# Carrying the gated residual sum and the gate in the sorted rows, and writing the output from the expert stage

## The chip, the cores and the metric

The kernel runs on one core of one Trainium2 chip. The metric is device time in microseconds (us): 1386.12 us, the median of 3 runs of the kernel before (1385.27 to 1390.16).

## The reference

Input x has 32 batches of 256 tokens of 128 features. A modulation gives six vectors a batch (sa, ca, ga, sb, cb, gb). What matters here is the second half, with x after the first half:

```python
h = _layernorm(x) * (1 + cb) + sb
r = h + mla_attention(rmsnorm(h))          # the inner residual
y = moe(rmsnorm(r))                        # 4 experts, one per token (argmax)
x = x + gb * (r + y)
```

So the output row of a token is (x + gb r) + gb y, where gb is one vector per batch, and y comes from the one expert that the token's logits choose.

## The kernel before, in words

The program is written out engine by engine with semaphores; `turns` (line 632) runs a body with a lag for each step, some turns unrolled, the others in a hardware loop. It has five parts.

1. Set-up and the first half (`linear_attention`), up to about 442 us.
2. **The batch stage** (`body` on each engine, 32 batches, a software pipeline over 8 lags, NORM to ROUTE; a turn has 8 slots). A turn works on attention scores of one batch, and on projections, norms and routing of others. In slot 2 VectorE adds the attention's output to `r_res` (`r_ready`, L1400). In slot 3 GpSimd makes `la_rs`; in slot 4 it waits for exponentials, masks them (`keys_after_queries`, L1037), makes `s2r` (`rstd`, L1027 and L1030) and adds the rotated halves (`rotated`, L1045). VectorE waits for `s2r` in slot 5 (L1374, L1376), ScalarE for the rotated sum (L1129). In slot 6 GpSimd scatters the batch's 256 rows, 129 numbers each (the normed row and the token's number), with two indirect DMAs (L1084) into `rows_dram`, sorted by expert.
3. **The plan** (L1441 to L1461): VectorE counts the rows of the experts and makes `table` (expert and first row of each of 68 tiles of 128 rows); GpSimd scatters filler rows behind each expert's rows (L1091).
4. **The expert stage** (`tile_body`, 68 tiles of one expert each). SyncE loads a tile's rows (L989) three turns ahead. VectorE copies the expert's two weight matrices and biases to fixed places (L1469, L1470; L1481, L1482), each pair after a register read of `table` (`values_load`, L914), and the token numbers (L1476). TensorE transposes the rows (L1716), computes the hidden layer (L1736, L1739) and the output (L1724, L1726). ScalarE copies the output from PSUM (L1208, `ys_ready`), and GpSimd scatters it by token number into `y_dram` (L1100).
5. **The last stage** (`out_body`, 16 turns of 2 batches): SyncE loads `y_dram` back and the gates, VectorE computes (y + r) * gb + x with three operations (L1494, L1497, L1502), and SyncE stores `out` (L1008).

SyncE's queue carries every plain DMA in program order, GpSimd's queue the indirect ones. Within an engine the order is as the code has it: `tile_body` on VectorE is, before:

```python
dve.tensor_copy(w1_now[n.par][:, :], w1[:, bass.ds(e_hid * HID, HID)]).then_inc(S["hidden_set"], 1)
dve.tensor_copy(b1_now[n.par][:, :], bias3[:, bass.ds(e_hid * HID, HID)]).then_inc(S["hidden_set"], 1)
...
dve.tensor_copy(to[n.c % 4][:, :], xs[n.c % 4][:, D:D + 1]).then_inc(S["to_ready"], 1)
...
dve.tensor_copy(w2_now[n.par][:, :, :], w2[:, bass.ds(e_out * HT, HT), :]).then_inc(S["output_set"], 1)
dve.tensor_copy(b2_now[n.par][:, :], bias3[:, bass.ds(e_out * D + NE * HID, D)])\
```

## Time and profile before

| | |
|---|---|
| median of 3 runs | 1386.12 us (1385.27 to 1390.16) |
| the profiled execution | 1385.11 us, its span 1383.3 us |
| TensorE busy | 1080.0 us (78%) |
| VectorE busy | 1035.6 us (75%) |
| ScalarE busy | 624.7 us (45%) |
| GpSimd busy | 625.0 us (45%) |
| DMA packets | 112770, 92.43 MB |

The span is what the profiler sees of one execution; the execution's own time has 1.8 us more around it. The 40 slices of the profile page are 34.6 us each: the batch stage fills slices 14 to 33, the expert stage most of 35 to 38, the last stage the last slice and a third. A share of busy time is a mean over these stages, so each stage is read by itself.

### The profile page before, as it was taken

To read this page: it belongs to the slowest core of one execution; us is meant where nothing else is said; L and a number is where in the kernel's file an instruction comes from. 1 tells how busy PE (TensorE), PEld (TensorE's weight loads), DVE (VectorE), ACT (ScalarE), POOL (GpSimd) and SP (SyncE) were. 2 spreads that over 40 slices of the span, in tenths; PEclk is the share of its full clock that TensorE was granted. 3 is DMA by queue.
4 is the path that set the end of the run, shared out by engine and by line. 5 is a ranking of instruction groups with operands and counts; after the bars stand their busy time and mean duration, and the time that the engine had idled before them with its cause. 6 is when DMAs were issued, how large, how long until landed. Compare 5 with 4: busy or idle time off the path is not lost.

```text
span 1383.3 us, 34129 instructions
## 1 busy us (share of the span) xinstructions
PE 1080.0 (78%) x9664; PEld 769.9 (56%) x9664; DVE 1035.6 (75%) x2752; ACT 624.7 (45%) x1489; POOL 625.0 (45%) x896
## 2 busy tenths in 40 slices
PE   3768888888884379888888888888888873999950
PEld 1456455554643246656555565655565652999950
DVE  2858787787874379988988988988989853555547
ACT  2423544545441126555555555555555551444420
POOL 0522222122223436666666666666666543344420
PEclk9979999999996579999999999999999985999985
DMA  7100000000000354334334434434434400121138
GB/s 216 34 5 5 8 4 8 4 8 4 8 4 4 67 113 103 89 88 103 93 88 101 95 85 100 92 87 98 97 92 90 89 12 27 53 59 57 55 97 236
DMA packets 112770, 92.43 MB, mean 67 GB/s; under 512 B 12739, under 2 KB 104547, under 8 KB 109318
## 3 DMA queue, kind: packets, MB, share of 16 engines
q1 hardware_dynamic: 108358, 82.75, 25.4%
q0 software_dynamic: 4352, 8.96, 2.0%
q8 instruction: 28, 0.46, 0.1%
q14 instruction: 32, 0.26, 0.1%
HBM read 51.44 MB, written 39.44 MB: 66 GB/s over the span
## 4 chain that ended last, share of the span: by engine, by line
PE 23%; DVE 20%; issue 12%; ACT 4%; DMA 3%; POOL 3%; DVEq 1%; ACTq 0%; SPq 0%; POOLq 0%
PE PS L1739 5%; PE PS L1726 5%; DVE nm L1249 4%; DVE a L1407 2%; PE PS L1551 2%; ACT pexp L1117 2%; PE PS L1668 2%; DVE rt L1267 1%; PE PS L1576 1%; DMA o_sb<-y_dram 1%; PE PS L1736 1%; PE PS L1515 1%; PE PS L1571 1%; PE PS L1669 1%; DVE xn L1353 1%
## 5 line engine op out<-in xcount | busy, mean ns | idle before, releaser
L1249 DVE TENSOR_REDUCE nm<-PS 128x2 f32<-128x512 f32 (+1 forms) x384 | 255.0, 683 | 37.4 <-PE PS L1576 27.1
L1117 ACT ACTIVATE pexp<-PS 128x512 f32<-128x512 f32 x384 | 215.1, 596 | 141.3 <-PE PS L1528 95.1
L1037 POOL TENSOR_SCALAR_AFFINE_SELECT pexp<-pexp 128x512 f32<-128x512 f32 x256 | 167.4, 654 | 158.7 <-ACT pexp L1117 158.1
L1551 PE MATMUL PS<-pexp,v 128*32 128x256 f32 (+1 forms) x2048 | 111.1, 335 | 1.0 <-ACT o_sb L1123 0.6
L1100 POOL DMA_INDIRECT y_dram<-rt,to x68 | 65.3, 961 | 102.1 <-ACT rt L1208 81.8
L1576 PE MATMUL PS<-ks,qs 128*128 128x256 bf16 x512 | 97.7, 273 | 0.0
L1571 PE MATMUL PS<-above_sb,ident_b 128*128 128x256 bf16 x256 | 71.4, 279 | 27.0 <-DVE nm L1249 22.7
L564 PE MATMUL PS<-qg_bd,kg 128*128 128x512 f32 x128 | 59.4, 607 | 26.9 <-DVE sg L429 25.1
L1528 PE MATMUL PS<-qs,ks 128*128 128x256 bf16 x512 | 79.9, 277 | 0.2 <-DMA qs<-negmax_dram 0.2
L221 POOL TENSOR_SCALAR ln_ve<-ln_mv 128x4 f32<-128x4 f32 x16 | 3.7, 230 | 168.8 <-DVE ln_mv L367 168.8
L1551 PEld LDWEIGHTS PS<-pexp,v 128*32 128x32 f32 x2048 | 54.0, 110 | 45.5 <-issue 20.2
L1739 PE MATMUL PS<-pexp 128*128 128x128 f32 x544 | 76.9, 285 | 0.0
L1726 PE MATMUL PS<-o_sb,pexp 128*128 128x128 f32 x544 | 75.3, 281 | 0.0
L1084 POOL DMA_INDIRECT rows_dram<-a,row_at x64 | 64.7, 1011 | 20.3 <-issue 16.8
L237 POOL TENSOR_TENSOR x_res<-x_res,yg 128x512 f32 (+1 forms) x16 | 20.3, 1268 | 108.7 <-DVE yg L403 108.7
L1515 PE MATMUL PS<-ident_sb,a 128*128 128x128 f32 x128 | 28.4, 305 | 52.5 <-DVE a L1407 41.2
L1213 ACT ACTIVATE pexp<-PS 128x512 f32<-128x512 f32 x68 | 40.6, 598 | 59.8 <-PE PS L1739 34.8
L1739 PEld LDWEIGHTS PS<-pexp 128*128 128x128 f32 x544 | 67.5, 195 | 0.0
L550 PE MATMUL PS<-wvg,hT 128*128 128x512 f32 x128 | 59.1, 604 | 9.7 <-DVE og L472 9.7
L1726 PEld LDWEIGHTS PS<-o_sb,pexp 128*128 128x128 f32 x544 | 66.2, 192 | 0.5
L1469 DVE COPY pexp<-w 128x512 f32 x68 | 29.2, 430 | 46.9 <-PE PS L1739 25.5
L319 ACT ACTIVATE sq<-PS 128x1024 f32<-128x1024 f32 x16 | 16.4, 1025 | 104.5 <-PE PS L593 104.5
(236 smaller groups left out, 2937.4 us busy)
## 6 DMA issues: line engine op xcount, KB each, us to landing
parts_dram<-parts SPq DMA_DIRECT2D x64, 192.0 KB, 2.1
qs<-parts_dram SPq DMA_DIRECT2D x32, 384.0 KB
ks<-parts_dram SPq DMA_DIRECT2D x32, 384.0 KB
parts_dram<-parts SPq DMA_DIRECT2D x64, 128.0 KB, 1.8
pexp<-rows_dram SPq DMA_DIRECT2D x68, 64.5 KB, 1.8
mod_bc<-rowmod_dram SPq DMA_DIRECT2D x32, 128.0 KB, 3.0
parts_dram<-parts SPq DMA_DIRECT2D x64, 64.0 KB, 1.5
o_sb<-y_dram SPq DMA_DIRECT2D x16, 256.0 KB, 4.1
```

The costliest lines, as they stand in the source:

```text
L564: pe.matmul(PS[:, 4 + j, :], kg[:, j * P:(j + 1) * P], qg_bd[:, j, :, :].rearrange("p h t -> p (h t)"), start=True, stop=True).then_inc(S[ ...
L1037: pool.affine_select(out=buf, in_=buf, compare_op=ALU.is_ge, fill=0.0, base=0, pattern=[[0, 4], [1, P]], channel_multiplier=-1).then_inc(S ...
L1084: pool.indirect_dma_start(rows_dram[:, :], bass.IndirectOffsetOnAxis(row_at[:, t:t + 1], 0), a2[s.par][:, t, :], None).then_inc(rows_out, 16)
L1100: pool.indirect_dma_start(y_dram[:, :], bass.IndirectOffsetOnAxis(to[n.c % 4][:, 0:1], 0), ys[n.c % 4][:, :], None).then_inc(y_out[n.c % 4 ...
L1117: act.activation(pexp[:, hg % 2, x * 512:(x + 1) * 512], PS[:, PB[g % 2], :], ACT.Exp, scale=float(MD) ** -0.5).then_inc(S["prob_ready"], 1)
L1249: dve.tensor_reduce(to, PS[:, XB[g % 2], :].rearrange("p (h k) -> p h k", h=heads), AX.X, ALU.max, negate=True)\
L1528: mm = pe.matmul(bank[:, c * T:(c + 1) * T], k[:, 4 * hg + 2 * x + c, 0:P], q[:, 4 * hg + 2 * x + c, :], start=True, stop=True)
L1551: mm = pe.matmul(PS[32 * c:32 * c + 32, OB, o], v1[s.par][:, kt, rd, e, c, :], pexp[:, hg % 2, pr], start=(kt == 0 and e == 0), stop=(kt = ...
L1571: pe.matmul(bank.rearrange("p (h k) -> p h k", h=2)[:, :, P:2 * P], ident_b[:, :], above[:, :].unsqueeze(1).broadcast_to([P, 2, P]), start ...
L1576: mm = pe.matmul(bank[:, c * T:(c + 1) * T], q[:, h, P:2 * P], k[:, h, :], start=False, stop=True, skip_group_check=True)
L1726: mm = pe.matmul(bank, hidT[n.par][:, m, :], w2_now[n.par][:, m, :], start=False, stop=(m == HT - 1))
L1739: mm = pe.matmul(PS[:, HB[n.par], m * P:(m + 1) * P], w1_now[n.par][:, m * P:(m + 1) * P], xsT[n.par][:, :], start=False, stop=True, skip_ ...
```

## The change

The sorted row grows from 129 to 385 numbers (`ROW`): the normed row, the token number, the sum x + gb r (from `RES`) and gb (from `GB`).

- Batch stage: SyncE loads the batch's gate into the row buffer `a2` (128 KB, a turn ahead). GpSimd, in slot 3 ahead of `keys_after_queries` of slot 4, multiplies `r_res` by the gate and adds `x_res` (two operations on 128x256). The indirect DMAs then write rows of 1540 bytes rather than 516, the filler rows and four spare blocks too.
- Expert stage: SyncE issues a second load for each tile (`rest`: the last 256 numbers of its rows). ScalarE's copy from PSUM is gone; VectorE multiplies the expert's output in PSUM by the gate (`prod`) and adds the sum (`ys`), as the last step of its turn. GpSimd scatters `ys` straight to `out`, and leaves out what is out of bounds (filler rows).
- The last stage is gone, with its 16 loads of `y_dram`, 16 loads of gates, 48 VectorE operations and 16 stores.
- Some buffers move onto `qs`, which the expert stage doesn't use.

```diff
@@ SyncE, batch stage, after the stack's loads @@
+                if on_(LATE):
+                    s = i + LATE
+                    if not isinstance(s.n, int) or s.n > 2:
+                        sp.wait_ge(rows_out, 16 * TB * (s.n + -2))
+                    sp.dma_start(a2[s.par][:, :, GB:ROW], rowmod_dram[bass.ds(s.n, 1), 3:4, :].broadcast_to([P, TB, D]))\
+                      .then_inc(gb_in[s.par], 16)
@@ SyncE, expert stage @@
+                if on_(REST):
+                    n = i + REST
+                    rest_row = row(table[0:1, 0, bass.ds(n.n, 1)], mybir.EngineType.SP, NE * REGION + (NE - 1) * P)
+                    wait(sp, "ys_ready", n + -4)
+                    sp.dma_start(rest[n.c % 4], rows_dram[bass.ds(rest_row, P), RES:ROW]).then_inc(rest_in[n.c % 4], 16)
@@ GpSimd, batch stage, slot 3 @@
+                    if j == 3 and on_(TAIL):
+                        s = i + TAIL
+                        pool.wait_ge(gb_in[s.par], 16 * (s.uses + 1))
+                        wait(pool, "r_ready", s)
+                        if not isinstance(s.n, int) or s.n > 2:
+                            pool.wait_ge(rows_out, 16 * TB * (s.n + -2))
+                        pool.tensor_tensor(a2[s.par][:, :, RES:GB], r_res[:, bass.ts(s.n, TB), :], a2[s.par][:, :, GB:ROW],
+                                           ALU.mult).then_inc(S["gated_ready"], 1)
+                        wait(pool, "gated_ready", s)
+                        pool.tensor_tensor(a2[s.par][:, :, RES:GB], a2[s.par][:, :, RES:GB], x_res[:, bass.ts(s.n, TB), :],
+                                           ALU.add).then_inc(S["rest_ready"], 1)
@@ GpSimd, expert stage @@
-                    pool.indirect_dma_start(y_dram[:, :], bass.IndirectOffsetOnAxis(to[n.c % 4][:, 0:1], 0),
-                                            ys[n.c % 4][:, :], None).then_inc(y_out[n.c % 4], 16)
+                    pool.indirect_dma_start(out_rows, bass.IndirectOffsetOnAxis(to[n.c % 4][:, 0:1], 0), ys[n.c % 4], None,
+                                            bounds_check=B * T - 1, oob_is_err=False).then_inc(y_out[n.c % 4], 16)
@@ ScalarE, expert stage @@
-                    act.activation(ys[n.c % 4][:, :], PS[:, YB[n.par], 0:D], ACT.Copy).then_inc(S["ys_ready"], 1)
@@ VectorE, expert stage, after the copies of b2 @@
+                if on_(BACK):
+                    n = i + BACK
+                    wait(dve, "y_mm", n)
+                    dve.wait_ge(rest_in[n.c % 4], 16 * (n.k + n.c // 4 + 1))
+                    dve.tensor_tensor(prod[n.c % 4], PS[:, YB[n.par], 0:D], rest[n.c % 4][:, D:2 * D], ALU.mult)\
+                       .then_inc(S["prod_ready"], 1)
+                    if not isinstance(n.n, int) or n.n >= 4:
+                        dve.wait_ge(y_out[n.c % 4], 16 * (n.k + n.c // 4))
+                    wait(dve, "prod_ready", n)
+                    dve.tensor_tensor(ys[n.c % 4], prod[n.c % 4], rest[n.c % 4][:, 0:D], ALU.add)\
+                       .then_inc(S["ys_ready"], 1)
@@ TensorE, ahead of the output product @@
-                    wait(pe, "ys_ready", n + -2)
+                    wait(pe, "prod_ready", n + -2)
```

`out_body` is taken out on SyncE and VectorE.

Two places in the program's order. The first is VectorE in the expert stage, the second of the four turns in the loop's body; the order prints a semaphore under the name that its number has in the first half, so `H_ready` and `H_step` are `y_mm`, `o_ready` and `bd_ready` are `hidT_mm`, and `kHT_ready` is `prod_ready`. Before:

```order
L914 ISA
L914 TENSOR_LOAD table
L914 ISA x2
L891 REGISTER_ALU
L1469 ISA [waits o_ready]
L1469 COPY pexp<-w 128x512
L1470 ISA
L1470 COPY parts<-bias 96x512
L1476 CAST to<-pexp 128x1 [waits y_out1,tile_in1]
L1481 ISA [waits H_ready]
L1481 COPY o_sb<-w2e 128x512
L1482 COPY parts<-bias 96x128
```

and in the changed kernel, from the turn's second weight copy to the next turn's first (qs is where `rest`, `prod` and `ys` lie):

```order
L1479 ISA [waits H_step]
L1479 COPY o_sb<-w2e 128x512
L1480 ISA
L1480 COPY parts<-bias 96x128
L1486 TENSOR_TENSOR qs<-PS,qs 128x128 [waits rest_in3,H_step]
L1491 TENSOR_TENSOR qs<-qs 128x128 [waits kHT_ready,y_out3]
L912 ISA
L912 TENSOR_LOAD table
L912 ISA x2
L890 REGISTER_ALU
L1467 ISA [waits bd_ready]
L1467 COPY pexp<-w 128x512
```

The two new operations stand between the turn's last copy and the next turn's register read, and the second waits for the first.

The second place is GpSimd in the batch stage, slots 3 and 4 of a turn in the loop. Before:

```order
L1027 TENSOR_SCALAR la_ve<-la_mv 128x2 [waits ff_la_mean]
L1030 TENSOR_TENSOR la_rs<-la_ve,mhalf 128x2 [waits ff_la_eps,ff_la_ready]
L891 ISA
L1037 AFFINE_SELECT pexp<-pexp 128x4x128 [waits ff_prob_ready]
L1027 TENSOR_SCALAR s2e<-s 128x2 [waits ff_t_sq]
L1030 TENSOR_TENSOR s2r<-s2e,mhalf 128x2 [waits ff_t_eps,ff_a2_ready]
```

and in the changed kernel:

```order
L1022 TENSOR_TENSOR la_rs<-la_ve,mhalf 128x2 [waits ff_la_eps,ff_la_ready]
L1063 ISA
L1066 REGISTER_ALU [waits ff_r_ready,gb_in0]
L1067 ISA [waits rows_out]
L1067 TENSOR_TENSOR a_0<-r_res,a_0 128x2x128
L1070 REGISTER_ALU [waits A_ready]
L1070 TENSOR_TENSOR a_0<-a_0,x_res 128x2x128
L890 ISA
L1029 AFFINE_SELECT pexp<-pexp 128x4x128 [waits ff_prob_ready]
```

The product and the sum stand between `la_rs` and the select, and so ahead of `s2r` and of the rotated sum behind it (here `A_ready` is `gated_ready`).

## Rows read from the trace of the kernel before

**Rows 1.** The profile page, its first line.

```profile
span 1383.3 us, 34129 instructions
```

**Rows 2.** Stretches: us, busy PE, PEld, DVE, ACT, POOL (count); clock, DMA share, GB/s.

```profile
482.00:1116.00 634.00, 541.12 (x5532) 373.00 (x5532) 562.70 (x1617) 353.49 (x989) 402.40 (x651) 0.99 0.41 93
...
1178.00:1333.00 155.00, 153.78 (x1473) 151.37 (x1472) 86.03 (x332) 69.56 (x199) 63.42 (x66) 1.00 0.19 55
...
1337.10:1383.30 46.20, 0.00 (x0) 0.00 (x0) 32.67 (x48) 0.00 (x0) 0.00 (x0) 0.52 0.79 227
```

**Rows 3.** Timeline, GpSimd, a batch turn: start, duration, instruction, [idle before <- releaser].

```profile
814.66 0.69 POOL L1030 TENSOR_TENSOR s2r<-s2e,mhalf 128x2 f32<-128x2 f32 x1 [0.15 <-POOL s2e L1027]
...
830.82 0.73 POOL L1064 TENSOR_TENSOR r_res<-xc,mod_bc 128x256 f32 x1 [0.18 <-POOL xc L1061]
...
832.57 0.70 POOL L1030 TENSOR_TENSOR la_rs<-la_ve,mhalf 128x2 f32<-128x2 f32 x1 [0.15 <-POOL la_ve L1027]
...
834.00 0.64 POOL L1037 TENSOR_SCALAR_AFFINE_SELECT pexp<-pexp 128x512 f32<-128x512 f32 x1 [0.73 <-ACT pexp L1117]
...
835.07 0.69 POOL L1030 TENSOR_TENSOR s2r<-s2e,mhalf 128x2 f32<-128x2 f32 x1 [0.15 <-POOL s2e L1027]
```

**Rows 4.** Timeline, VectorE and ScalarE, the same turn.

```profile
831.58 0.33 DVE L1237 BATCH_NORM_AGGREGATE la_mv<-la_st 128x2 f32<-128x6 f32 x2
...
835.90 0.58 DVE L1374 COPY a<-token 128x2 f32 x1 [0.40 <-POOL s2r L1030]
...
836.58 0.42 ACT L1129 ACTIVATE parts<-rt 128x256 bf16<-128x256 f32 x1 [2.16 <-POOL rt L1045]
...
840.13 0.69 DVE L1249 TENSOR_REDUCE nm<-PS 128x2 f32<-128x512 f32 x1 [0.80 <-PE PS L1576]
```

**Rows 5.** Timeline, VectorE and GpSimd, the last turn of the batch stage.

```profile
1152.62 0.42 DVE L1400 TENSOR_TENSOR r_res<-r_res,PS 128x256 f32<-128x256 f32 x1 [1.40 <-PE PS L1643]
...
1153.96 0.19 POOL L1027 TENSOR_SCALAR s2e<-s 128x2 f32<-128x2 f32 x1 [5.67 <-ACT sqk L1135]
```

**Rows 6.** Timeline, VectorE, expert stage: a loop's start, then its third turn.

```profile
1206.90 0.43 DVE L1469 COPY pexp<-w 128x512 f32 x1 [0.56 <-issue]
...
1213.78 0.43 DVE L1469 COPY pexp<-w 128x512 f32 x1 [0.56 <-PE PS L1739]
...
1214.95 0.43 DVE L1481 COPY o_sb<-w2e 128x512 f32 x1 [0.38 <-PE PS L1726]
1215.29 0.18 DVE L1482 COPY parts<-bias 96x128 bf16 x1
1216.03 0.43 DVE L1469 COPY pexp<-w 128x512 f32 x1 [0.56 <-issue]
```

**Rows 7.** The register read's line, 1190 to 1320 us: queue, count, ns min/median/max, first and last start.

```profile
L914 DVEq FUSED_REGOPS  x183: 57/190/190, 1190.3 to 1319.3; - x183
L914 DVEq TENSOR_LOAD <-table x113: 298/304/315, 1189.9 to 1319.0; - x113
```

**Rows 8.** VectorE's prices: a group of lines (batch stage), a timeline row (last stage).

```profile
L1400 DVE TENSOR_TENSOR r_res<-r_res,PS 128x256 f32 x21 | 8.5, 403 | 0.0
```

```profile
1339.97 0.69 DVE L1494 TENSOR_TENSOR pexp<-o_sb,r_res 128x512 f32<-128x512 f32 x1 [7.66 <-DMA o_sb<-y_dram]
```

**Rows 9.** SyncE's waits in the expert stage: us in total, times, longest.

```profile
SPq L891 <- DVE to L1476: 53.9, 56, 1.9
```

**Rows 10.** The chain that ended last: the last scatter of the expert stage.

```profile
1334.89 2.24 DMA y_dram<-rt,to
```

**Rows 11.** Timeline, GpSimd, the start of the batch stage.

```profile
455.08 0.72 POOL L1061 TENSOR_TENSOR xc<-xn,mod_bc 128x256 f32<-128x256 f32 x1 [4.02 <-DMA mod_bc<-rowmod_dram]
```

**Rows 12.** Timeline, GpSimd and VectorE, end of the batch stage; one line's instructions, expert stage.

```profile
1121.88 1.80 POOL L1037 TENSOR_SCALAR_AFFINE_SELECT pexp<-pexp 128x512 f32<-128x512 f32 x3
...
1121.94 1.80 DVE L1285 TENSOR_TENSOR nparts<-nr,nparts 128x32 bf16<-128x32 f32 x1
```

```profile
L1470 DVE COPY parts<-bias x56: 281/351/420, 1191.1 to 1318.0; 96x512 bf16 x56
```

More of the change, by code:

```diff
@@ L799, in feed_forward @@
         s2r = sb("s2r", [P, TB])
-        a2 = [sb(f"a2_{n}", [P, TB, D + 1]) for n in range(3)]
+        a2 = [sb(f"a2_{n}", [P, TB, ROW]) for n in range(3)]
         a2T = sb("a2T", [D, T])
@@ L828, in feed_forward @@
         xsT = [pexp[:, 0, 2 * HID + (2 + n) * D:2 * HID + (3 + n) * D] for n in range(2)]
[L829 to L833 removed]
+        rest = [free[1][:, n * 2 * D:(n + 1) * 2 * D] for n in range(4)]
+        prod = [free[2][:, n * D:(n + 1) * D] for n in range(4)]
+        ys = [free[2][:, (4 + n) * D:(5 + n) * D] for n in range(4)]
         to = [sb(f"to{n}", [P, 1], U32) for n in range(4)]
@@ L852, in feed_forward @@
         mod_in = sem("mod_in")
-        gb_in = [sem("gb_in0"), sem("gb_in1")]
+        gb_in = [sem(f"gb_in{n}") for n in range(3)]
+        rest_in = [sem(f"rest_in{n}") for n in range(4)]
         rows_out = sem("rows_out")
@@ L1081, in body @@
                         wait(pool, "number_ready", s)
+                        wait(pool, "rest_ready", s)
                         apart(pool)
@@ L1486, in _ @@
             turns(dve, tile_body, *TILE_TURNS)
-            def out_body(i, on_):
-                if on_(0):
-                    s = i
-                    old_r, old_x = (x[:, bass.ts(s.n, 2 * TB), :].rearrange("p (b t) d -> p b t d", b=2)
-                                    for x in (r_res, x_res))
-                    dve.wait_ge(gat_in[s.par], 16 * (s.uses + 1))
-                    dve.tensor_tensor(fin1[s.par], gat[s.par], old_r, ALU.add).then_inc(S["fin1_ready"], 1)
-                    dve.wait_ge(gb_in[s.par], 16 * (s.uses + 1))
-                    wait(dve, "fin1_ready", s)
-                    dve.tensor_tensor(fin2[s.par], fin1[s.par], gate[s.par].unsqueeze(2).broadcast_to([P, 2, TB, D]),
-                                      ALU.mult).then_inc(S["fin2_ready"], 1)
-                    if not isinstance(s.n, int) or s.n >= 2:
-                        dve.wait_ge(res_out[s.par], 16 * s.uses)
-                    wait(dve, "fin2_ready", s)
-                    dve.tensor_tensor(res[s.par], fin2[s.par], old_x, ALU.add).then_inc(S["res_ready"], 1)
-            turns(dve, out_body, *OUT_TURNS)
         @block.tensor
```

58 lines of the change are left out of this document (15 added, 43 removed).

## The prediction

> **What bounds the kernel now.** I read the stretches by stage first, since shares over the whole span mix them. In the batch stage [rows 2] VectorE is busy 562.7 of 634 us: it is nearly the bound, TensorE next at 541. In the expert stage TensorE is busy 153.8 of 155 us and looks like the bound alone. In the last stage, from 1337.1 us to the end of the span at 1383.3 [rows 1, 2], only VectorE and the DMA queues work.
>
> Then the timelines, for who waits last. A batch turn repeats every 20.41 us (`s2r` at 814.66 and at 835.07 [rows 3]). VectorE's idle time in one is small: 0.40 us for GpSimd's `s2r`, and 0.80 us for a score that TensorE makes late [rows 4]. The second wait hangs on the first: that score comes after `k_mm`, which needs ScalarE's `v`, which stands in ScalarE's order behind the copy of the rotated sum, and that copy waits for GpSimd (2.16 us idle, released by `rt` [rows 4]). So `s2r` and `rt` of GpSimd are on the cycle that sets the turn, though GpSimd itself is busy only 402 of 634 us.
>
> The expert stage's VectorE is the surprise. Its instructions take 86 of 155 us, yet it hardly rests. A loop of four turns takes 9.13 us (1206.90 to 1216.03 [rows 6]), 2.28 us a tile. From the first weight copy to the second it takes 1.00, 1.30, 1.17 and 1.00 us in the four turns, and this recurs to 0.01 us in nearly all of 14 loops, also where the wait for TensorE ahead of it varied; 0.34 us more to the last copy; from there to the next turn 0.74 us, 1.03 where the loop turns over. Rows 6 show the third turn: 1.17, 0.34, 0.74. The sum is 4.47 + 1.36 + 3.25 = 9.08 us of the 9.13. What fills it is the instruction queue: a register read takes 0.304 us, the register operations behind it 0.190 and 0.057 [rows 7], and there are two of them a tile. I read this as VectorE's queue having some 0.01 us a tile to spare beside TensorE.
>
> **The change part by part.** The profiled execution took 1385.11 us, 1.8 above its span and 1.0 below the median of the three runs (1386.12); the sum is made against it.
>
> *Last stage.* The last scatter lands at 1334.89 + 2.24 = 1337.13 [rows 10]. All behind it goes: 46.2 us [rows 2], its DMAs, 48 VectorE operations and the waits alike.
>
> *GpSimd's product and sum, batch stage.* Priced by `r_res<-xc,mod_bc`, same size and engine: 0.73 us, with 0.18 between two that depend on each other [rows 3]: 1.64 us. Before, `la_rs` ends at 833.27 and the select starts at 834.00, after 0.73 us of idle time. Neighbours in this queue overlap by some 0.05 us in the rows, so the select would start 1.64 - 0.10 = 1.54 after `la_rs`, 0.81 later than now. The idle 0.73 covers the rest; without it the cost would be the whole 1.54. Behind the select are `s2e`, `s2r` and `rt`, all 0.81 later, and VectorE and ScalarE wait for these. All steps from there to the next turn's `la_mv` (831.58 [rows 4]) follow, and `la_rs` waits for that: the turn grows by 0.81 us. The waits of the new step are met: `r_ready` stands ahead of `la_mv` (831.58) in VectorE's order, and the gate was loaded a turn earlier. 27 turns have all steps: 21.9 us. In the five turns at the end the chain is thin and exposed. In the last, the sum that gives `r_ready` ends at 1153.04 and `s2e` starts at 1153.96 [rows 5]; with 1.64 for the pair and 0.24 for the two hand-overs it starts 0.96 later. In the one before, two selects stand ahead of the pair and no idle time behind it: 1.5. I take 0.4 for each of the other three, which have idle time behind the pair. Sum 3.6. **Batch stage +25.5 us.** Bounds: nothing, if the cycle has slack that I miss; 1.54 in each of 32 turns, 49 us, if the idle time isn't there to cover. I take a value near 0.81, since the idle row is regular.
>
> *The wider rows.* The gate's load and the scatters add some 0.39 MB a turn to 93 GB/s x 20.4 us = 1.9 MB, at a DMA share of 0.41 [rows 2]. The queues have room, and the load stands behind the stack's loads: nothing. If the scores had to wait for it, it would cost up to 0.13 MB at 227 GB/s [rows 2], 0.6 us a turn. Ahead of the batch stage four spare blocks grow by 0.52 MB on the queue that carries `mod_bc`, for which GpSimd waits 4.02 us [rows 11]: 0.52 MB at 227 GB/s is **2.3 us**. Filler rows grow alike, but GpSimd issues them spaced: only the last one's growth shows, **0.7 us**.
>
> *VectorE's pair, expert stage.* A 128x256 operation that reads PSUM takes 0.403, 128x512 takes 0.69 [rows 8]; the line through them gives 0.27 for 128x128 (0.26 to 0.30). The last copy (0.18 us) starts 0.74 us ahead of the next turn's first one [rows 6], and the register read with its operations fills most of that (0.304 + 0.190 + 0.057 [rows 7]). Now the read stands behind the sum. The product starts about 0.10 after the last copy starts and ends 0.27 later; the sum waits for it in VectorE's own queue, so the queue can't go on, and starts 0.05 after that: 0.42. I add 0.08, my choice, since a copy can be dispatched ahead of its start and a sum that waits can't. So the next turn starts 0.50 us later, and as the queue had nothing to spare, the tile takes 2.78 us. Of 68 tiles some 66 lie in full turns: **+33 us.** Bounds: the engine's own time for the pair without any wait, 0.35, gives 23; 0.70, if waits and register operations add two more steps, gives 46; and nothing, if the queue isn't the bound. ScalarE loses a copy that nobody needs sooner. TensorE then waits about half a microsecond a tile. The filling of ScalarE's place at the very end costs 0.3 us.
>
> *SyncE's second load.* SyncE waits 53.9 us in 56 tiles for `to` [rows 9], 0.96 of 2.28 us: it uses 1.32 a tile. A second read and load of 0.9 us makes 2.2, below 2.78: nothing.
>
> *The port that VectorE and GpSimd share.* Three selects of GpSimd held up a small VectorE operation for all of their 1.80 us [rows 12], so compute on GpSimd does block it. Beside the new pair in the batch stage VectorE reads PSUM (scores and projections), where I see no such stretching: nothing. In the expert stage the bias copy that meets GpSimd's scatter takes 0.42 at most against 0.281 [rows 12], so a scatter holds up VectorE for 0.14 us, not for its 0.96. The Trainium skill says otherwise (SBUF — State Buffer, section "SBUF: two separate sides"): the pair of ports is "an exclusive lock", held by whoever starts first for the whole instruction. By that rule, the second weight copy, which now starts 0.7 us into the scatter, would wait 0.26 us more, and the sum would be 17 us higher.
>
> Sum: 25.5 + 33 + 2.3 + 0.7 + 0.3 - 46.2 = +15.6, so **1400.7 us** (1.1% above the median). The last stage is worth its 46 us, and the two stages ahead pay more than that for it.
>
> **Rivals.**
> 1. *VectorE's queue isn't the bound in the expert stage* (the other side, faster). Place: the register read after `ys`. If the reads overlap the pair, TensorE goes on at 2.28 us a tile. It decides below about 0.25 us of real cost a tile, where the total turns to a gain. For it: the timeline names TensorE as releaser before most copies; against it: the constant 1.00 and 1.17. The stage then costs 2 us instead of 33: 1369.7. Chance 0.10.
> 2. *GpSimd's pair is hidden in the batch stage*: only the end turns pay, 1400.7 - 21.9 = 1378.8. Against it: the wait for `s2r` in every turn. 0.08.
> 3. *Both real, the expert stage half as dear*, as TensorE's share of the 9.13 us leaves more room than I count: 0.25 us a tile, 1384. 0.17.
> 4. *The port is held for whole scatters*: 0.26 x 66 = 17 more, 1418. 0.07.
> 5. *SyncE becomes the bound*: with both loads at 1.5 us each a tile takes 3.0: (3.0 - 2.28) x 66 = 48 rather than 33, 1416. 0.06.
>
> That the last stage isn't really gone is no rival: nothing stands behind the scatters in the order.
>
> **How the numbers follow.** My own case has 0.52, mostly between 1392 and 1408 (0.6 to 1.0 us a batch turn, 0.40 to 0.60 a tile). Half a per cent, 6.9 us, is about what can be told from no change, so 1379.2 to 1393.0 is "same". Faster: rival 1 and most of rival 2, 0.15. Same: rival 3, the rest of 2 and the low edge of mine, 0.22. Slower: 0.63. The range 1379 to 1416 leaves out rival 1 below, part of rival 2, and the upper ends of 4 and 5: about 0.2.
>
> **What would show it.** Right: a batch turn of 21.2 us, with VectorE's wait for `s2r` at about 1.2 us; a tile at 2.78 us, VectorE without waits for TensorE there and TensorE idle about 0.5; the span ending some 2.3 us after the last scatter's issue; `mod_bc` about 2 us later. Wrong: a turn still at 20.4, or a tile at 2.3. Waits of VectorE for `y_out` or `rest_in` in the expert stage would mean that the transfers bind, which I price at nothing.

## The result and the profile after

| | before | after |
|---|---|---|
| median of 4 runs each, us | 1385.71 | 1412.51 |
| profiled execution, us | 1385.11 | 1410.42 |
| its span, us | 1383.3 | 1408.6 |

The change makes the kernel slower: ratio 1.0181, 95% interval 1.0154 to 1.0208. The interval lies above 1 as a whole; whether the loss is more than 2% it leaves open. The profiled executions differ by 25.3 us, where 15.6 was forecast. The ledger by stage, read from the two timelines by the same marks:

| stretch, from mark to mark | before | after | difference | forecast |
|---|---|---|---|---|
| to the first `xc` of the batch stage | 455.08 | 456.45 | +1.37 | +2.3 |
| batch stage, to the last `row_at` | 705.00 | 723.95 | +18.95 | +25.5 |
| to the first transpose of a tile | 12.95 | 13.43 | +0.48 | +0.7 |
| expert stage, to the last scatter's start | 161.86 | 207.57 | +45.7 | +33.3 |
| from there to the end of the span | 48.41 | 7.20 | -41.2 | -46.2 |

Of the first line 0.64 us was there already when VectorE scaled `wq` ahead of the stage, so that 0.73 is left for the spare blocks. That is an upper figure: from `wq` to the first `xc` it was 12.56 us before and 13.29 in the change, but 12.69 in e12 below, which has the old rows, and 12.74 to 13.31 in the other kernels with wide rows.

**Stages.** Stretches of the profile after: us, busy PE, PEld, DVE, ACT, POOL (count); clock, DMA share, GB/s.

```profile
482.00:1116.00 634.00, 523.09 (x5354) 360.71 (x5358) 549.01 (x1585) 344.24 (x969) 429.07 (x696) 0.99 0.49 110
1200.00:1390.00 190.00, 154.82 (x1401) 141.32 (x1399) 111.21 (x442) 49.00 (x128) 65.32 (x62) 1.00 0.31 88
```

Against [rows 2], VectorE and TensorE are less busy per microsecond in the batch stage and GpSimd more: a chain has grown, not the work of the busiest engine. In the expert stage no engine is full now, and TensorE has fallen from 99% to 81%.

**A batch turn.** Timeline of GpSimd, then of VectorE, in the kernel after.

```profile
841.14 0.70 POOL L1022 TENSOR_TENSOR la_rs<-la_ve,mhalf 128x2 f32<-128x2 f32 x1 [0.15 <-POOL la_ve L1019]
841.81 0.64 POOL L1067 TENSOR_TENSOR a<-r_res,a 128x256 f32<-128x256 f32 x1
842.62 0.69 POOL L1070 TENSOR_TENSOR a<-a,x_res 128x256 f32<-128x256 f32 x1 [0.17 <-POOL a L1067]
843.26 0.63 POOL L1029 TENSOR_SCALAR_AFFINE_SELECT pexp<-pexp 128x512 f32<-128x512 f32 x1
...
844.33 0.70 POOL L1022 TENSOR_TENSOR s2r<-s2e,mhalf 128x2 f32<-128x2 f32 x1 [0.15 <-POOL s2e L1019]
```

```profile
845.17 0.59 DVE L1372 COPY a<-token 128x2 f32 x1 [1.09 <-POOL s2r L1022]
```

Here `a<-r_res,a` (L1067) and `a<-a,x_res` (L1070) are the new product and sum. The idle 0.73 us ahead of the select [rows 3] is filled, and the select starts 1.42 us after the end of `la_rs`, where it was 0.73 before: +0.69. VectorE's wait for `s2r` went from 0.40 [rows 4] to 1.09, by the same 0.69. The typical turn is 21.10 us instead of 20.41; over 24 intervals between the starts of `xc` the means are 21.11 and 20.46.

**A tile.** Timeline of VectorE in the kernel after, one turn of the expert stage and the next one's first copy.

```profile
1247.75 0.43 DVE L1467 COPY pexp<-w 128x512 f32 x1 [0.65 <-issue]
1248.09 0.28 DVE L1468 COPY parts<-bias 96x512 bf16 x1
1248.29 0.14 DVE L1474 CAST to<-pexp 128x1 uint32<-128x1 f32 x1
1248.75 0.53 DVE L1479 COPY o_sb<-w2e 128x512 f32 x1 [0.31 <-issue]
1249.20 0.17 DVE L1480 COPY parts<-bias 96x128 bf16 x1
1249.30 0.28 DVE L1486 TENSOR_TENSOR qs<-PS,qs 128x128 f32<-128x128 f32 x1
1249.68 0.29 DVE L1491 TENSOR_TENSOR qs<-qs 128x128 f32<-128x128 f32 x1
1250.63 0.43 DVE L1467 COPY pexp<-w 128x512 f32 x1 [0.66 <-issue]
```

The register reads' line (queue, count, ns min/median/max) and the waits of VectorE, TensorE and SyncE from 1210 to 1380 us (us in total, times, longest):

```profile
L912 DVEq FUSED_REGOPS  x182: 57/190/190, 1210.4 to 1379.1; - x182
L912 DVEq TENSOR_LOAD <-table x112: 299/304/331, 1210.5 to 1378.7; - x112
```

```profile
DVE pexp L1467 <- issue: 42.0, 56, 1.1
DVE o_sb L1479 <- issue: 23.2, 56, 0.7
DVE to L1474 <- DMA out<-qs,to: 0.3, 1, 0.3
```

```profile
PE PS L1716 <- DVE parts L1480: 12.8, 14, 1.1
PE PS L1716 <- issue: 12.0, 28, 1.0
PE PS L1716 <- DVE qs L1486: 8.3, 14, 0.6
```

```profile
SPq L890 <- DVE to L1474: 21.7, 42, 1.1
```

Four turns of a loop take 12.08 us (1235.67 to 1247.75), 3.02 a tile. VectorE waits for no other engine any more, only for its own queue ("issue", 1.16 us a tile), and TensorE idles 33.1 us in 56 tiles ahead of the output product (L1716), 0.59 each; for 12.0 of the 33.1 the profile names no releaser. From the last bias copy to the next turn's first copy it was 0.74 us [rows 6]; now it is 0.10 to the product, 0.38 from the product to the sum, and 0.95 from the sum to the next turn: 1.43, or 0.69 more.

**The end.** The closing instructions of GpSimd and VectorE in the kernel after, and then of GpSimd in the kernel before (ns, start in us).

```profile
L742 DVEq DRAIN  x1: 303/303/303, 1400.3 to 1400.3; - x1
L742 POOLq DRAIN  x1: 7164/7164/7164, 1401.2 to 1401.2; - x1
```

```profile
L741 POOLq DRAIN  x1: 7347/7347/7347, 1334.5 to 1334.5; - x1
```

The last scatter lands 2.3 us after its issue, yet the span goes on for 7.2. What fills it is a closing DRAIN of GpSimd. It was there before too, as long, but it began at 1334.5 us and lay wholly under the last stage. Its record opens ahead of the last scatter's, which runs from 1401.40 to 1402.38 us here; it ends 5.96 us behind that scatter's end, and before it was 5.95.

### The profile page after: what moved, and what is told of

Same layout as the page of the kernel before. It is cut to its first block, busy times and chain, and to the rows that moved or that the text cites. A ratio compares the mean times of both kernels' runs of the same rounds, so it can differ in the third digit from the quotient of the medians.

```text
span 1408.6 us, 34864 instructions
## 1 busy us (share of the span) xinstructions
PE 1087.9 (77%) x9664; PEld 766.1 (54%) x9664; DVE 1034.2 (73%) x2840; ACT 605.3 (43%) x1421; POOL 670.8 (48%) x960
## 4 chain that ended last, share of the span: by engine, by line
issue 18%; DVE 17%; POOL 9%; PE 9%; DVEq 6%; ACT 4%; DMA 2%; POOLq 1%; ACTq 0%; SPq 0%
DVEq L912 4%; DVE a L1405 2%; POOL pexp L1029 2%; ACT pexp L1121 2%; DVE nm L1247 2%; PE PS L1660 2%; POOL rt L1037 2%; POOL xc L1053 1%; POOL a L1067 1%; PE PS L1661 1%; DVE rt L1265 1%; DVE xn L1351 1%; DVE qs L1486 1%; ACT laT L1183 1%; PE PS L1507 1%
## 5 line engine op out<-in xcount | busy, mean ns | idle before, releaser
L1104 POOL DMA_INDIRECT out<-qs,to x68 | 71.5, 1052 | 141.9 <-DVE qs L1491 111.6
L1563 PE MATMUL PS<-above_sb,ident_b 128*128 128x256 bf16 x256 | 71.4, 279 | 27.6 <-DVE nm L1247 23.2
L1088 POOL DMA_INDIRECT rows_dram<-a,row_at x64 | 64.8, 1012 | 21.2 <-issue 17.4
L584 PE MATMUL PS<-v_sb,att 128*128 128x64 f32 x512 | 62.3, 283 | 0.1
```

What stands on the lines that cost most here:

```text
L584: pe.matmul(PS[:, 4 + j // 2, (j % 2) * DV + h * GV:(j % 2) * DV + (h + 1) * GV], att[:, j, h, :], v_sb[:, j, h * GV:(h + 1) * GV], start= ...
L1088: pool.indirect_dma_start(rows_dram[:, :], bass.IndirectOffsetOnAxis(row_at[:, t:t + 1], 0), a2[s.par][:, t, :], None).then_inc(rows_out, 16)
L1104: pool.indirect_dma_start(out_rows, bass.IndirectOffsetOnAxis(to[n.c % 4][:, 0:1], 0), ys[n.c % 4], None, bounds_check=B * T - 1, oob_is_e ...
L1563: pe.matmul(bank.rearrange("p (h k) -> p h k", h=2)[:, :, P:2 * P], ident_b[:, :], above[:, :].unsqueeze(1).broadcast_to([P, 2, P]), start ...
```

## The experiments

Twelve kernels. The time is the median where a number of runs stands in parentheses, and else that of the one profiled execution, as are the stretches in every row. The kernel before, run again beside them, had medians of 1386.47 us (e1 to e4), 1385.51 (e5 to e8) and 1386.22 (e9 to e12); ratios below are to these. "Turn" is the mean interval between starts of `xc` in the batch stage, "batch" and "expert" are the stretches of the ledger.

| kernel | us | turn | batch | expert | end |
|---|---|---|---|---|---|
| before | 1385.1 | 20.46 | 705.0 | 161.9 | 48.4 |
| after | 1410.4 | 21.11 | 723.9 | 207.6 | 7.2 |
| e1_no_pair | 1395.04 | 20.52 | 706.6 | 207.6 | 7.2 |
| e2_pair_slot0 | 1418.79 (4 runs) | 21.33 | 733.9 | 207.7 | 7.2 |
| e3_one_read | 1385.16 (10 runs) | 21.17 | 727.2 | 180.9 | 7.2 |
| e4_pool_waits | 1416.82 | 21.11 | 727.2 | 207.8 | 8.6 |
| e5_pair_slot4 | 1410.07 | 20.91 | 720.9 | 207.6 | 7.2 |
| e6_pair_split | 1415.86 | 21.18 | 729.7 | 208.0 | 7.2 |
| e7_no_rest_load | 1415.12 | 21.11 | 724.0 | 209.7 | 7.2 |
| e8_prod_early | 1385.13 (10 runs) | 21.13 | 724.1 | 180.4 | 7.2 |
| e9_gated_one_read | 1380.81 (10 runs) | 21.17 | 722.8 | 181.1 | 7.2 |
| e10_pool_applies | 1415.69 | 21.12 | 724.0 | 213.8 | 7.2 |
| e11_pool_one_read | 1416.46 (4 runs) | 21.17 | 722.6 | 214.3 | 7.2 |
| e12_before_one_read | 1382.85 (10 runs) | 20.46 | 704.8 | 160.1 | 48.8 |

Where the batch stage's code is the change's own, its length still spreads from 723.9 to 727.2 us, with the typical turn constant: single intervals are a microsecond or more longer here and there (e3's first in this count is 22.2 us). The clock accounts for the long ones: e3's interval holds 3.4 us in which TensorE's granted clock was 0.50, that is 1.2 and not 2.4 GHz. The row of that stretch in e3 (the third number from the end is the clock):

```profile
579.71:583.12 3.41, 3.41 (x22) 2.68 (x21) 2.94 (x11) 1.56 (x4) 1.02 (x3) 0.50 0.19 58
```

Near 500 us the kernel before has 6.8 us at 0.50, e1, e3 and e4 have 6.8 to 10.2, and the change has none; the intervals of `xc` that hold them are 15.6 to 16.9 us, where the change's is 14.8. The start of the stage shifts too, from 454.1 to 459.1 us over all kernels. So in a single execution some 5 us of the whole mean nothing, and I read the turn and the stretch instead, the turn without such intervals where it matters.

### The batch stage: what the pair costs, and where

e1 takes GpSimd's two operations out and leaves the wide rows:

```diff
+            for n in range(3):
+                pool.memset(a2[n][:, :, RES:GB], 0.0).then_inc(S["rest_ready"], 1)
...
-                        pool.tensor_tensor(a2[s.par][:, :, RES:GB], r_res[:, bass.ts(s.n, TB), :], a2[s.par][:, :, GB:ROW],
-                                           ALU.mult).then_inc(S["gated_ready"], 1)
-                        wait(pool, "gated_ready", s)
-                        pool.tensor_tensor(a2[s.par][:, :, RES:GB], a2[s.par][:, :, RES:GB], x_res[:, bass.ts(s.n, TB), :],
-                                           ALU.add).then_inc(S["rest_ready"], 1)
...
```

> GpSimd's product and sum of a batch are left out (the residual's columns of a sorted row are set once, to zero; everything else, the wide rows, their scatters and the load of the gate, stays). Theory A, that the pair sits on the batch turn through VectorE's wait for s2r: 27 turns of 21.11 us go back to 20.41 us, 18.9 us less, a profiled execution of about 1391.5 us; the wait of L1372 for s2r goes back from 1.09 to about 0.40 us. Theory B, that the wide rows (larger scatters, 16 KB more traffic a batch, the port) or SyncE's added load stretch the turn: it stays at 21.1 us and the run within 3 us of 1410.

GpSimd's `la_rs` in the timeline of e1, and VectorE's wait for `s2r`:

```profile
837.02 0.70 POOL L1024 TENSOR_TENSOR la_rs<-la_ve,mhalf 128x2 f32<-128x2 f32 x1 [0.15 <-POOL la_ve L1021]
...
857.44 0.70 POOL L1024 TENSOR_TENSOR la_rs<-la_ve,mhalf 128x2 f32<-128x2 f32 x1 [0.15 <-POOL la_ve L1021]
```

```profile
DVE a L1364 <- POOL s2r L1024: 10.0, 27, 1.0
```

Theory A holds: 20.42 us between the two, the wait 0.37 us a turn (10.0 / 27). The time is 1395.04 us where 1391.5 was expected; 1.5 of the difference lie ahead of the batch stage and most of the rest in intervals at the lower clock. Of the 18.95 us that the batch stage lost, e1 gives back 17.4. The other 1.6 can't be put down to the wide rows: 1.1 of them is one interval of 21.61 us, which holds 3.4 us at a granted clock of 0.50, and the mean of the other 23 is 20.47 us, where the kernel before has 20.46.

e2 puts the same pair where GpSimd idled 1.65 us in every turn, one turn later:

```diff
+                    if j == 0 and on_(ROUTE):
+                        s = i + ROUTE
...
-                    if j == 3 and on_(TAIL):
-                        s = i + TAIL
...
```

> GpSimd's product and sum stand one turn later, in slot 0 behind the first mask, where GpSimd idles 1.65 us for ScalarE in every turn; nothing is left out. Theory A (only the place of the pair costs): turn 20.4 to 20.5 us, 17 to 19 us less than the change, 1391.5 to 1394 us, ratio to the kernel before 1.004 to 1.006; the wait for s2r back to 0.4 us. Rival (GpSimd or the shared port is full, so the pair costs wherever it stands): turn 21.0 us or more, 1407 to 1414 us.

Theory A fell. The wait for `s2r` went (10.8 us in 27 turns, as without the pair), and the turn still grew to 21.33 us, in the rival's region, with a time beyond the rival's: 1418.79 us, ratio 1.023 (1.019 to 1.0269). The change's ratio is 1.0181 and the two intervals overlap; that e2 is the slower is read from the turn, 21.33 against 21.11. The timeline of VectorE and GpSimd there shows what came in its place:

```profile
834.86 0.62 POOL L1052 TENSOR_TENSOR a<-r_res,a 128x256 f32<-128x256 f32 x1
834.99 0.55 DVE L1279 TENSOR_TENSOR nr<-nm,nparts 128x32 f32<-128x32 f32 x1
835.58 0.18 DVE L1281 CAST nparts<-nr 128x32 bf16<-128x32 f32 x1
835.66 0.68 POOL L1055 TENSOR_TENSOR a<-a,x_res 128x256 f32<-128x256 f32 x1 [0.17 <-POOL a L1052]
835.79 0.60 DVE L1283 TENSOR_TENSOR nparts<-nr,nparts 128x32 bf16<-128x32 f32 x1
```

L1279 takes 0.19 us in the change, L1283 too. Here each ends within 0.06 us of the end of GpSimd's operation that had begun before it (835.54 against 835.48, 836.39 against 836.34), and L1281, which meets none, takes its 0.18. So VectorE was held until GpSimd's operation was done. The Trainium skill puts it down to a port that the two share (SBUF — State Buffer, section "SBUF: two separate sides"): against a GpSimd operation that reads SBUF and began first, a VectorE operation with two inputs in SBUF waits for the whole instruction. Here the trace agrees: 0.55 and 0.60 us for 0.19. The means over the batch stage say how it adds up, against the change, in us a piece: L1283 +0.30, L1279 +0.29, L1324 +0.28, L1277 +0.10, L1281 +0.08, and L1351 twice -0.14, together +0.8 a turn, less the 0.6 of `s2r`'s wait: +0.2, and the turn grew by 0.22.

That gave the theory its second part, which e5 and e6 test (one execution each). e5 has the pair behind slot 4's `rotated`; e6 leaves the product there and puts the sum in slot 5, behind the power of `s1r`. The diff is e6's; in e5 the sum follows the product directly:

```diff
                     if j == 4 and on_(PROJ):
                         rotated(i + PROJ, 0)
+                    if j == 4 and on_(TAIL):
...
+                        pool.tensor_tensor(a2[s.par][:, :, RES:GB], r_res[:, bass.ts(s.n, TB), :], a2[s.par][:, :, GB:ROW],
+                                           ALU.mult).then_inc(S["gated_ready"], 1)
...
+                    if j == 5 and on_(TAIL):
...
+                        pool.tensor_tensor(a2[s.par][:, :, RES:GB], a2[s.par][:, :, RES:GB], x_res[:, bass.ts(s.n, TB), :],
+                                           ALU.add).then_inc(S["rest_ready"], 1)
```

> GpSimd's product and sum both stand in slot 4 behind the rotary sum of rt, where GpSimd idles 1.18 us in every turn; nothing is left out. The theory now has two parts: the pair costs where VectorE waits for GpSimd's s2r (slot 3), and it costs where VectorE works on two operands of SBUF beside it (slot 0: L1279 and L1283 went from 0.19 to 0.55 and 0.60 us, and the turn to 21.33 us). In slot 4 the pair meets L1374 (two copies of a, 0.47 us) and L1271 (rr, 0.41 us): turn 20.5 to 20.9 us, 1394 to 1405 us. If only the wait for s2r counted: 20.4 us, 1391.5 us. If GpSimd's added work costs its 1.3 us of span wherever it stands: 21.1 us or more, 1410 us or more.

> The product stands in slot 4 behind the rotary sum (an idle stretch of 1.18 us), the sum in slot 5 behind the power of s1r, where VectorE is at maxima out of PSUM; nothing is left out. By the theory of two parts (s2r's wait, and meetings with VectorE's operations on SBUF): turn 20.4 to 20.6 us, 1391.5 to 1397 us, and below the run with the whole pair in slot 4. If the added work costs wherever it stands: 21.1 us, 1410 us.

VectorE's lines in the batch stage: of e5, then two of e6 (count, busy us, mean ns, idle before).

```profile
L1374 DVE TENSOR_SCALAR a<-r_res,s2r 128x128 f32 (+1 forms) x56 | 26.2, 508 | 0.0
```

```profile
L1333 DVE TENSOR_TENSOR parts<-rr,parts 128x256 bf16<-128x256 f32 x62 | 34.2, 551 | 0.7 <-ACT parts L1135 0.7
L1273 DVE TENSOR_TENSOR rr<-rt,parts 128x256 f32<-128x256 f32 x62 | 33.3, 536 | 0.9 <-ACT parts L1135 0.9
...
L1376 DVE TENSOR_SCALAR a<-r_res,s2r 128x128 f32 (+1 forms) x54 | 25.3, 509 | 0.0
```

In the change L1374 takes 275 ns a piece. In e5 it takes 508, two of them a turn, +0.47, and VectorE's other lines keep their times: 20.47 of the turn without the pair (e1) and 0.47 make 20.94, measured 20.91. For the turn that was the forecast, at its far end; the time, 1410.07, lies 5 us above its range, as the stage began 2.6 us later than in the change and its first seven intervals, one of them with 6.8 us at a granted clock of 0.50, took 1.6 longer. e6 was to be the cheaper and is the dearer, 21.18, near the 21.1 that was forecast for a cost that doesn't depend on the place (1415.86 us): I had read the free stretches off a trace in which the product's own delay of VectorE (0.47) had not yet happened, and with that shift the pair met the next operations on SBUF as well (rr and parts, 0.12 and 0.13 a piece more, two of each a turn). For the port and against a cost of GpSimd's work as such speak these lengthened lines, and that e5's turn, with the same work, is the shorter; that the shift is why e6 met them was not tried by itself.

### The expert stage: which queue

e3 takes one of VectorE's two register reads away by copying both layers' weights for the tile ahead, with four buffers instead of two for the second layer's:

```diff
-                if on_(SECOND):
-                    n = i + SECOND
-                    e_out = row(table[0:1, 1, bass.ds(n.n, 1)], mybir.EngineType.DVE, NE - 1)
-                    wait(dve, "y_mm", n + -2)
-                    dve.tensor_copy(w2_now[n.par][:, :, :], w2[:, bass.ds(e_out * HT, HT), :]).then_inc(S["output_set"], 1)
+                if on_(ROWS):
+                    n = i + ROWS
+                    wait(dve, "y_mm", n + -4)
+                    dve.tensor_copy(w2_now[n.c % 4][:, :, :], w2[:, bass.ds(e_hid * HT, HT), :]).then_inc(S["output_set"], 1)
...
```

(The copies of the second layer's bias follow their weights in both.) e7 takes SyncE's second read and load away:

```diff
-                if on_(REST):
-                    n = i + REST
-                    rest_row = row(table[0:1, 0, bass.ds(n.n, 1)], mybir.EngineType.SP, NE * REGION + (NE - 1) * P)
-                    wait(sp, "ys_ready", n + -4)
-                    sp.dma_start(rest[n.c % 4], rows_dram[bass.ds(rest_row, P), RES:ROW]).then_inc(rest_in[n.c % 4], 16)
...
+            dve.memset(free[1][:, 0:8 * D], 0.0).then_inc(plan, 1)
```

> VectorE reads the tile's expert once and copies the weights of both layers for the tile ahead (the second layer's weights in four buffers instead of two); nothing is left out, and SyncE's two loads, the product, the sum and GpSimd's scatter stay. Theory A, that VectorE's serial queue sets the tile of 3.02 us: the second read, with 0.6 us of engine idle ahead of L1479, goes: tile 2.35 to 2.45 us, 68 tiles, 38 to 45 us less, 1365 to 1372 us. Rival SyncE or its second load bounds the tile: 3.0 us as now, within 3 us of 1410. Rival TensorE's arithmetic and its handshakes: the tile falls only to the 2.28 us of before or stops short of it with VectorE waiting on TensorE, 50 us less at most.

> SyncE's second register read and second load of each tile are left out (the residual sum and the gate that VectorE applies are a buffer set once to zero). Theory A (VectorE's queue sets the tile): tile 3.02 us as in the change, 1408 to 1412 us in one profiled execution. Rival (SyncE's queue, its second load or the DMA traffic sets it): tile 2.4 to 2.8 us, 1370 to 1396 us.

e7 gained nothing: expert stage 209.7 us against 207.6, though SyncE then waited 1.7 us a tile for VectorE's `to` (the wait's row, 1210 to 1380 us). Its 1415.12 us are above the 1412 of theory A, 2.5 of them from the time ahead of the batch stage; why the stage took 2.1 more is open.

```profile
SPq L890 <- DVE to L1469: 94.9, 55, 2.6
```

So neither SyncE nor its second load paces a tile.

e3 took 26.7 us off the expert stage, where 38 to 45 were expected. Its median is 1385.16, ratio to the kernel before 0.9986 (0.9968 to 1.0005): the change's whole loss is back with one register read less. The edit also moves the second layer's copies a tile ahead; no run separates the two, but the change's VectorE waited at no buffer that this could have freed, and the same edit gives the kernel before next to nothing (e12). VectorE's lines from 1220 to 1360 us, its waits from 1210 to 1370, and three rows of the timeline:

```profile
L1468 DVE COPY pexp<-w 128x512 f32 x54 | 23.1, 427 | 39.2 <-issue 33.7 <-PE PS L1731 5.5
...
L1480 DVE COPY parts<-bias 96x128 bf16 x54 | 14.9, 276 | 0.0
```

```profile
DVE pexp L1468 <- PE PS L1731: 6.5, 9, 1.0
DVE to L1475 <- DMA out<-qs,to: 4.0, 10, 0.9
```

```profile
1261.53 1.07 POOL L1105 DMA_INDIRECT out<-qs,to  x1 [1.80 <-DVE qs L1491]
...
1262.26 0.36 DVE L1480 COPY parts<-bias 96x128 bf16 x1
1262.36 0.28 DVE L1486 TENSOR_TENSOR qs<-PS,qs 128x128 f32<-128x128 f32 x1
```

The idle time ahead of L1479, 0.41 us a tile (23.2 / 56), is gone; L1480 went from 177 to 276 ns, because it now meets the scatter and ends with it (1262.62 against 1262.60). That costs nothing further on: the product starts 0.10 us after the start of L1480, as in the change. The tile fell by 0.43 on the mean, from 3.02 to 2.59 (36 tiles in the middle). Where nothing disturbs it, four turns take 9.90 us, 2.48 a tile, so 0.54 less: L1479 starts 0.49 us sooner in the turn (the idle 0.41, and 0.08 by which it now starts before the end of L1475), and 0.03 each are saved at L1479 itself and at the loop's turnover. Of the 0.54 the mean loses 0.11 again in waits that the change hardly had, for TensorE and for the landing of a scatter. I had expected 0.6, from the row with the longest idle time where the mean was wanted.

e8 moves, on top of e3, the product ahead of the copies of the second layer's weights and bias, so that the sum hardly waits for it.

```diff
                     dve.tensor_copy(to[n.c % 4][:, :], xs[n.c % 4][:, D:D + 1]).then_inc(S["to_ready"], 1)
+                if on_(BACK):
+                    n = i + BACK
+                    wait(dve, "y_mm", n)
+                    dve.wait_ge(rest_in[n.c % 4], 16 * (n.k + n.c // 4 + 1))
+                    dve.tensor_tensor(prod[n.c % 4], PS[:, YB[n.par], 0:D], rest[n.c % 4][:, D:2 * D], ALU.mult)\
+                       .then_inc(S["prod_ready"], 1)
...
```

> On top of the version with one register read (1385.16 us): the product stands ahead of the two copies of the second layer's weights, the sum stays behind them, so that the queue no longer stands at the sum's wait for the product, and the next read can begin earlier; nothing is left out. Theory A: 0.10 us of gap goes and up to 0.3 us of the 0.65 us ahead of L1468 is covered, 0.2 to 0.35 us of 68 tiles, 14 to 24 us less: 1361 to 1371 us. Rival (TensorE's arithmetic, the scatter's landing or the round trip of a buffer now paces the tile): within 4 us of 1385.

The rival held: 1385.13 (ratio 0.9988, 0.997 to 1.0006), and 180.4 us for the stage. VectorE's waits from 1210 to 1365 us:

```profile
DVE pexp L1468 <- PE PS L1733: 27.1, 53, 0.7
DVE qs L1480 <- PE PS L1720: 19.6, 33, 1.0
```

The idle time ahead of L1468 (0.5 us a tile) is no longer the queue's but a wait for TensorE, and the product, asked for earlier, waits for its `y`. Order alone moves the wait.

e10 gives product and sum to GpSimd, with ScalarE's copy out of PSUM as before; e11 adds e3 and the pair's place of e9.

```diff
+                    pool.tensor_tensor(ys[n.c % 4], prod[n.c % 4], rest[n.c % 4][:, D:2 * D], ALU.mult)\
...
+                    pool.tensor_tensor(ys[n.c % 4], ys[n.c % 4], rest[n.c % 4][:, 0:D], ALU.add)\
...
+                    act.activation(prod[n.c % 4], PS[:, YB[n.par], 0:D], ACT.Copy).then_inc(S["prod_ready"], 1)
...
-                    dve.tensor_tensor(prod[n.c % 4], PS[:, YB[n.par], 0:D], rest[n.c % 4][:, D:2 * D], ALU.mult)\
...
-                    dve.tensor_tensor(ys[n.c % 4], prod[n.c % 4], rest[n.c % 4][:, 0:D], ALU.add)\
...
```

> ScalarE copies a tile's y out of PSUM as in the kernel before, and GpSimd does product and sum ahead of its scatter; VectorE does neither, and reads its two registers as in the change. Nothing is left out; the batch stage is the change's. Theory A (VectorE's product, sum and the blocked queue set the tile of 3.02 us): tile 2.3 to 2.6 us, 25 to 45 us less than the change, 1365 to 1385 us. Rival B (GpSimd becomes the bound, or its two operations and its scatter hold up VectorE's copies at the port): tile 2.7 us or more, 1390 us or more, with VectorE's copies longer than 0.43 us.

> The edits of the two kernels before it together: one register read, the pair of the batch stage in slots 4 and 5, and ScalarE with GpSimd in place of VectorE for the last step of a tile. Nothing is left out. Theory A: TensorE or GpSimd paces the tile at 2.3 to 2.5 us: 1350 to 1365 us. Rival B (meetings at the port): tile 2.6 us or more, 1370 us or more.

Rival B in both, 1415.69 and 1416.46 us (e11: ratio 1.0228, 1.0206 to 1.025). GpSimd's lines in e10, 1220 to 1360 us:

```profile
L1113 POOL DMA_INDIRECT out<-qs,to x47 | 47.5, 1011 | 42.2 <-issue 41.4 <-ACT qs L1220 0.9
L1108 POOL TENSOR_TENSOR qs<-qs 128x128 f32<-128x128 f32 x46 | 24.1, 523 | 3.6
L1105 POOL TENSOR_TENSOR qs<-qs 128x128 f32<-128x128 f32 x47 | 22.8, 484 | 1.7 <-ACT qs L1220 0.2
```

Scatter 1.01, product 0.48, sum 0.52 and 0.90 us of issue ahead of each scatter make 2.9 of the tile's 2.98: GpSimd is the bound. VectorE's copies are held up beside it as well, the second layer's weights from 481 to 556 ns and its bias from 176 to 473, but VectorE still idles ahead of its copies. e11's tile, without one of VectorE's reads, is 3.03, no better. The tile is 3.0 us long with the step on either engine.

e12 asks whether the kernel before would have gained from e3's edit as well.

> The kernel before with one register read of VectorE a tile and the second layer's weights in four buffers; nothing is left out, and the last stage stays. Theory A (there VectorE waited on TensorE at L1469 and L1481, so its queue was not all that paced the tile of 2.28 us): within 6 us of the kernel before, 1380 to 1386 us. Rival (its queue was the bound there as well): tile 2.0 us or less, 15 to 25 us less, 1361 to 1371 us.

Theory A held. Its tile is 2.30 us against 2.32 (36 tiles in the middle), its median 1382.85, ratio 0.9982 (0.9968 to 0.9996). VectorE's first wait there, 1180 to 1330 us:

```profile
DVE pexp L1471 <- PE PS L1740: 63.6, 61, 1.3
```

With a read less, VectorE waits 1.04 us a tile for TensorE, and the tile stays at 2.3 us: the bound is then on TensorE's side, and in the kernel before the two stood side by side.

### The end, and a version that beats both

e4 lets GpSimd wait for the landings before it ends its block.

> GpSimd waits for the landing of all scatters to the output before it ends its block; nothing is left out. The span ends 7.2 us after the last scatter's issue in the change, all of it GpSimd's closing DRAIN (7.16 us). Theory A (the drain has a fixed length of its own): it starts 2.3 us later, lasts 7.2 us still, and the run ends about 2.3 us later, 1412.7 us. Theory B (the drain lasts until something about 6 to 7 us behind the last scatter is done): it shrinks to about 4.9 us and the end stays, 1410.4 us. Theory C (it waits only for the landings, and is long because they are outstanding): it shrinks to under 1 us and the end comes 4 us sooner, 1406 us.

The closing DRAIN (its row in e4: 5945 ns, from 1408.8 us) is 1.2 us shorter, starts 2.6 later, and the end comes 1.4 us later after the last scatter's start (8.6 instead of 7.2). C is out: the landings are not what it waits for. What is fixed is the time from the end of GpSimd's own last instruction: in all thirteen other kernels here the DRAIN ends 5.95 to 5.96 us after the last scatter's instruction does, and in e4, where GpSimd had nothing left to do, it takes 5.95 by itself. So theory A holds, once the length is counted from there: the DRAIN's 7.16 us in the change are 0.2 ahead of the last scatter's start, 0.98 of the scatter and 5.96. What GpSimd does in them no run here shows. The rest of e4's 1416.82 us lies ahead of the end: the batch stage began 1.4 us later and took 3.2 longer, with stretches at the lower clock.

e9 joins e3 with the pair in slots 4 and 5, the product held back until VectorE's a of the batch (L1374 of the change) is done:

```diff
+                    if j == 4 and on_(TAIL):
...
+                        wait(pool, "a2_ready", s)
...
```

> Two edits on the change: one register read of VectorE a tile (1385.16 us by itself), and the pair moved to where it should meet no operation of VectorE on SBUF: the product in slot 4 behind VectorE's a (L1374), the sum in slot 5 behind s1r. Nothing is left out. Theory (s2r's wait and meetings at the port are all that the pair costs): batch turn 20.4 to 20.6 us, 14 to 19 us off 1385: 1366 to 1371 us, faster than the kernel before by 1.0 to 1.4%. Rival (GpSimd's later slots then hold VectorE or TensorE up, by the sum ahead of the mask of slot 6 and the scatters): turn 20.8 us or more, 1377 us or more.

1380.81 us, ratio 0.9958 (0.9941 to 0.9975): 0.4% below the kernel before, a small difference that the interval tells from none, and 2.2% below the change (1380.81 / 1412.51). Nearly all of that is e3's. The turn, 21.17 us on the mean, is no better than the change's: 19 of 24 intervals lie between 20.7 and 21.4, five at 21.9. That was the rival's case. L1377 keeps its 275 ns, but L1274 (rr) now meets the product (537 ns a piece against 417) and L1408 a select or the rotated sum (713 against 632).

What makes the five turns 0.9 longer is the clock: each of them, and none of the 19, holds a stretch of 3.4 us at a granted clock of 0.50. One of them, and the same part of another turn:

```profile
727.33:730.74 3.41, 3.41 (x30) 2.10 (x26) 3.04 (x13) 1.62 (x5) 1.63 (x3) 0.50 0.18 58
684.30:687.70 3.40, 3.26 (x41) 2.46 (x42) 3.12 (x12) 2.13 (x6) 1.22 (x2) 1.00 0.17 53
```

The four matmuls of L1616 take 421 ns each in the first and 275 in the second, and VectorE then waits 1.1 us for a score that TensorE makes late. e11, with the same batch stage, has five such intervals too, the change none; why the grant falls there no run shows, as TensorE had idled about 0.7 us just before in both turns. Without the five, e9's turn is 20.97 us, below the change's 21.11 and still 0.5 above e1's 20.47. Of the places tried (slots 0 and 4, and twice slots 4 and 5), none let the pair through free.

## Why the prediction was right, and where it was not

The direction, the two places of the loss and the gain's source were as forecast; the time is 0.8% above the forecast, inside the range. Step by step:

- *GpSimd's pair on the batch cycle.* Right in kind (e1). Oversized: +25.5 forecast, 18.95 measured. The operations took 0.64 and 0.69 us where `r_res<-xc,mod_bc` gave 0.73, so a typical turn grew by 0.69, not 0.81; on the mean of the 27 full turns it is 0.64, 17.3 us in all for 21.9. The five turns at the end cost 3.0 for 3.6, by the starts of `row_at`: 0.4, 0.0 and 0.1 where I took 0.4 each, 1.8 for 1.5 and 0.7 for 1.0. The first intervals, in which the pair does not run yet, came out 1.3 shorter; the kernel before had 6.8 us at a granted clock of 0.50 there and the change none. Rival 2 falls.
- *The wider rows.* Nothing forecast for the batch turn, and e1's 20.47 against 20.46 agrees. The spare blocks cost at most 0.7 rather than 2.3; why so little was not tried.
- *VectorE's pair in the expert stage.* This is the term that was mis-sized: 33.3 forecast, 45.7 measured, at my upper bound of 0.70 a tile. I put 0.42 from the last copy's start to the sum's and 0.08 for what follows. The first took 0.48 (0.10 and 0.38), and from the sum to the next turn it is 0.95 where I had implied 0.82. The register read starts only behind the sum's own start (1249.8 and 1249.68 us); what fills the remaining 0.1 was not taken apart. 0.19 a tile on 66 tiles is 12.5 us, and the term is off by 12.4. The mechanism stands: e7 excludes SyncE and the second load, e3 gives the loss back with one read of VectorE less, TensorE idles 0.59 where half a microsecond was named.
- *The queue had nothing to spare.* Right in that added time there went straight into the tile, and so was TensorE's nearness (e12): a shorter queue gains nothing in the kernel before. Rivals 1 and 3, with no or half the cost there, fall.
- *The last stage.* The step that failed: -46.2 forecast, -41.2 measured. I let the span end with the last landing, 2.3 us after its issue. In the trace of before GpSimd's closing DRAIN of 7.35 us stood at 1334.5 us; I gave engines' closing instructions no price, as they lay under the stage that was to go.
- *The port.* I priced it at nothing for the pair, since VectorE reads PSUM beside it in slot 3. For that slot it is right; in the places that e2, e5 and e6 tried it is not. For a scatter, the rule of the Trainium skill (SBUF — State Buffer, section "SBUF: two separate sides") asked for 0.26 us a tile more. L1479 went from 0.43 to 0.48 us on the mean, some 3 us in all: here a scatter holds VectorE up near its end, not for its whole length, while GpSimd's arithmetic in e2 held it for the whole. Rival 4 falls.
- *Rival 5, SyncE.* It named 3.0 us a tile, which is near the 3.02 measured, but for another reason: SyncE waits for VectorE in 42 of 56 tiles, and e7 takes its second load away for nothing.

The two misses upward (12.4 and 5.0 us) were partly covered by the batch stage's 6.5 the other way, which is luck.

## What to carry to other kernels

Where an engine's queue reads registers, a step that waits in that queue costs its own time and the read's that stands behind it: count from the moment the queue is free, and look for a read to share before looking for an order. When a last stage is to be cut, read what each engine's closing instructions would do once uncovered. Work put into an engine's idle time is not free where VectorE works on SBUF beside GpSimd: e2, e5 and e6 each paid there. Each such stretch has to be judged in the timeline as it will be after the move. Before two single executions are compared, look at the granted clock of the stretches that differ.
